# Writing the first and last quarter of a relative-position tile in two row halves, without two corners

## The diff under test

The write of a tile's first quarter becomes two transfers: rows 0 to 63 without their first 64 columns, and rows 64 to 127 in full. The write of the last quarter, which carries 128 more columns, becomes two as well: rows 0 to 63 in full, and rows 64 to 127 without their last 64 columns. The other two quarters are written as before. The semaphore of a quarter in two pieces rises by 32 instead of 16, and its four waits ask for that.

```diff
+        def landed(c):
+            return 32 if c in (0, QT - 1) else 16
...
             def write_g(n):
                 t, c = n // QT, n % QT
-                wide = CH + (P if c == QT - 1 else 0)
                 sp.wait_ge(g_copied, n + 1)
                 if c == QT - 1:
                     sp.wait_ge(tail_made, t + 1)
                 if n >= 4 * QT:
                     sp.wait_ge(added, n - 4 * QT + 1)
-                sp.dma_start(g_tab[t % 4, :, c * CH:c * CH + wide], g_sb[:, c * CH:c * CH + wide]).then_inc(g_out[c], 16)
+                first, last = c * CH, (c + 1) * CH
+                if c == 0:
+                    pieces = ((0, HD, first + HD, last), (HD, P, first, last))
+                elif c == QT - 1:
+                    pieces = ((0, HD, first, W), (HD, P, first, W - HD))
+                else:
+                    pieces = ((0, P, first, last),)
+                for r0, r1, x0, x1 in pieces:
+                    sp.dma_start(g_tab[t % 4, r0:r1, x0:x1], g_sb[r0:r1, x0:x1]).then_inc(g_out[c], 16)
...
-                sp.wait_ge(g_out[c], 16 * (t + 1))
+                sp.wait_ge(g_out[c], landed(c) * (t + 1))
...
-                    act.wait_ge(g_out[c], 16 * t)
+                    act.wait_ge(g_out[c], landed(c) * t)
...
-                    pool.wait_ge(g_out[QT - 1], 16 * j)
+                    pool.wait_ge(g_out[QT - 1], landed(QT - 1) * j)
```

More of the change, by code:

```diff
@@ L2134, in write_g @@
                     sp.wait_ge(added, n - 4 * QT + 1)
-                sp.dma_start(g_tab[t % 4, :, c * CH:c * CH + wide], g_sb[:, c * CH:c * CH + wide]).then_inc(g_out[c], 16)
+                first, last = c * CH, (c + 1) * CH
[7 more added lines that the diff above has]
+                    sp.dma_start(g_tab[t % 4, r0:r1, x0:x1], g_sb[r0:r1, x0:x1]).then_inc(g_out[c], 16)
             def read_pos(n):
                 t, c = n // QT, n % QT
-                sp.wait_ge(g_out[c], 16 * (t + 1))
+                sp.wait_ge(g_out[c], landed(c) * (t + 1))
                 if c < QT - 1:
-                    sp.wait_ge(g_out[c + 1], 16 * (t + 1))
+                    sp.wait_ge(g_out[c + 1], landed(c + 1) * (t + 1))
                 if n >= RING:
```

## What the kernel has to compute

```python
content_score = jnp.einsum('bshd,bthd->bhst', q + u_bias, k)
pos_score = jnp.einsum('bshd,thd->bhst', q + v_bias, p)
pos_score = rel_shift(pos_score)      # pad by one column, reshape, drop the first row
score = (content_score + pos_score) / np.sqrt(D)
attn = jax.nn.softmax(score, axis=-1)
ctx = jnp.einsum('bhst,bthd->bshd', attn, v)
```

## Where the time went without the edit

| | before |
|---|---|
| median of 3 runs | 4823.23 us (4813.05 to 4826.62) |
| profiled execution, its own time | 4820.66 us |
| span of its trace | 4818.9 us |
| TensorE, VectorE, ScalarE busy | 90%, 80%, 80% of the span |
| all DMA traffic | 1364.56 MB, mean 283 GB/s |
| HBM read, written | 703.33 MB, 653.33 MB |

### One profiled run, no edit

How to read it: one execution, slowest core, us unless ns; L and a number is a source line. 1 busy time by engine, 2 the same in 40 slices (tenths; PEclk the granted TensorE clock), 3 DMA queues, 4 the chain that set the end, 5 groups by cost and what they waited for, 6 DMA issues and landing times. The chain is left out here.

```text
span 4818.9 us, 128486 instructions
## 1 busy us (share of the span) xinstructions
PE 4353.8 (90%) x50824; PEld 2839.2 (59%) x50824; DVE 3869.7 (80%) x7441; ACT 3841.2 (80%) x4872; POOL 731.6 (15%) x1076
## 2 busy tenths in 40 slices
PE   7799797869999999999999999999999999969996
PEld 4477564536655556656555655655665566646674
DVE  8699555848888888888888888888888888867676
ACT  6587444649999989999999999999999999954542
POOL 3465333510000000000000000000000000002120
PEclk9899898979999999999999999999999999989998
DMA  7877234789999999999999999999999999951112
GB/s 222 212 182 177 88 104 148 249 275 349 362 365 352 359 359 357 352 365 362 352 367 360 350 351 358 357 359 356 363 350 353 367 353 351 351 207 44 35 35 70
DMA packets 506409, 1364.56 MB, mean 283 GB/s; under 512 B 55744, under 2 KB 220736, under 8 KB 500992
## 3 DMA queue, kind: packets, MB, share of 16 engines
q1 hardware_dynamic: 472896, 1304.40, 76.7%
q0 software_dynamic: 24256, 44.13, 3.4%
q10 hardware_dynamic: 8704, 8.39, 0.9%
HBM read 703.33 MB, written 653.33 MB: 282 GB/s over the span
## 5 line engine op out<-in xcount | busy, mean ns | idle before, releaser
L2310 DVE TENSOR_TENSOR f_lo<-f_t_ps,f_hi 128x512 f16<-128x512 f32 x2048 | 1317.9, 685 | 326.1 <-ACT f_hi L2365 320.5
L2356 ACT ACTIVATE f_g<-f_g_ps 128x1024 f32<-128x1024 f32 x1024 | 1050.0, 1025 | 251.8 <-PE f_g_ps L2202 244.1
L2372 ACT ACTIVATE f_s<-f_s,f_neg_max 128x1024 f32<-128x1024 f32 x1024 | 1179.4, 1152 | 14.7 <-DVE f_neg_max L2302 14.3
L2365 ACT ACTIVATE f_hi<-f_t_ps 128x1024 f16<-128x1024 f32 x1024 | 1044.5, 1020 | 7.9 <-PE f_t_ps L2251 7.9
L2295 DVE CUSTOM_DVE_ANT_0 f_s<-f_s_ps,f_s,f_run_max 128x1024 f32<-128x1024 f32 x768 | 980.3, 1276 | 86.1 <-issue 80.3
L2251 PEld LDWEIGHTS f_t_ps<-f_id,f_s 64*128 64x128 f32 x16384 | 669.9, 138 | 270.4 <-issue 186.8
L2231 PE MATMUL f_s_ps<-f_k,f_qc 128*128 128x512 f16 x2048 | 621.3, 385 | 173.1 <-DVE f_run_max L2295 151.4
L2251 PE MATMUL f_t_ps<-f_id,f_s 64*128 64x64 f32 x16384 | 709.0, 224 | 11.5 <-DVE f_lo L2310 6.2
L2263 PE MATMUL f_o_ps<-f_v,f_hi 128*128 128x129 f16 x8192 | 663.1, 223 | 0.0
L2195 PE MATMUL f_g_ps<-first_p,first_qv 128*128 128x512 f16 (+1 forms) x2240 | 617.7, 364 | 28.9 <-DMA first_p<-p_tab 20.4
L2263 PEld LDWEIGHTS f_o_ps<-f_v,f_hi 128*128 128x128 f16 x8192 | 481.4, 98 | 69.2
(11 more groups left out here) (233 smaller groups left out, 5932.8 us busy)
## 6 DMA issues: line engine op xcount, KB each, us to landing
f_s<-g_tab SPq DMA_DIRECT2D x1024, 512.0 KB, 5.9
g_tab<-f_g SPq DMA_DIRECT2D x768, 512.0 KB, 5.3
g_tab<-f_g SPq DMA_DIRECT2D x256, 576.0 KB, 5.5
qk_t<-qkv_qk_o SPq DMA_DIRECT2D x32, 512.0 KB, 4.3
q_tab<-tab_qo SPq DMA_DIRECT2D x16, 1024.0 KB, 5.1
win_q<-qk_t POOLq DMA_DIRECT2D x60, 256.0 KB, 8.9
win_v<-v_strips SPq DMA_DIRECT2D x64, 224.0 KB
v_strips<-qkv_v_o POOLq DMA_DIRECT2D x128, 88.0 KB, 4.4
```

The lines of the kernel that those rows point to most:

```text
L2310: nc.vector.tensor_tensor(by_half(lo_sb[:, n % 2])[:, half], t_ps[:, bank], by_half(hi_sb[:, n % 2])[:, half], ALU.subtract).then_inc(lo_h ...
L2356: nc.scalar.activation(g_sb[:, c * CH:(c + 1) * CH], g_ps[:], ACT.Copy).then_inc(g_copied, 1)
L2365: nc.scalar.activation(by_half(hi_sb[:, n % 2]), t_ps[:, first:second + 1:second - first], ACT.Copy).then_inc(hi_made, 1)
L2372: nc.scalar.activation(s_sb[:, n % RING], s_sb[:, n % RING], ACT.Exp, bias=neg_max[:, t % 2:t % 2 + 1], scale=sc).then_inc(exped, 1)
```

## Measured

The kernel now needs 1.7% more time.

The kernel with the split writes takes 4905.14 us (median, 4900.8 to 4908.03) against 4824.92 us for the kernel before: a ratio of 1.0169, 95% interval 1.0149 to 1.0189. It is 80 us slower, although it moves 8.4 MB less.

A forecast was written before the change was run, and what follows sets the result against it. Transfers and the compute loop were taken to bound the steady attention jointly. A bit under half of the 23.5 us for the bytes left out gave 4823 - 11 = 4812 us, 4790 to 4840 us in 8 of 10 cases.

The forecast's parts named there:

- Transfers and the compute loop bound the stretch jointly: Steady attention: DMA engines at 99% with 357 GB/s, TensorE busy 2.99 us and ScalarE 2.94 us of a 3.16 us quarter.
- a bit under half: Table writes: 8.4 MB fewer bytes, 23.5 us if DMA alone sets the pace; expected gain 11 us.
- It has room to issue them: SyncE in the steady attention: waits 1,600 us of the stretch, so it can issue two more transfers a tile.
- a part of the gain: DMA engines: 512 more transfers to finish, two of 64 rows a tile, eat some of the 23.5 us; no separate size.
- The engines get as many packets as before: DMA engines: splitting the writes leaves their packet count unchanged, only 512 more transfers to finish.
- The way to the other side: 64-row pieces use engines less evenly, land later, delay reads: 0.1 us a tile, 26 us, 4849 us; slower by over 0.3%: 0.24.

## Review

### Why the prediction was wrong

**The cause.** The forecast was a gain of 11 us. The kernel became 80 us slower because the two pieces of a quarter each read 64 neighbouring partitions of SBUF, and because there are two of them. With the split alone, at full width, it took 4923.63 us against 4824.37 (+99 us). With the same two transfers made of even and of odd rows it took 4856.51 us (+32 us). So 67 us come from where the rows lie, 32 us go with the second transfer, and the corners left out give back some 18 us. Pieces with alternate partitions but neighbouring rows of the table took 4858.65 us, the reverse 4932.59 us (4820.28 for the kernel before on that chip), so the place in SBUF counts and that in the table does not. The last quarter's packets of 4608 bytes took 191 to 192 ns on average from such pieces instead of 181 to 182.

The Trainium skill bears on this in "SBUF — State Buffer", in the section "Door 1: The DMA port swizzle (why `[64,N]` ≈ `[32,N]`)": partitions 0 to 63 are reached by 8 of SBUF's 16 DMA ports and 64 to 127 by the other 8. The 67 us agree with that, and so do the longer packets of the last quarter's pieces; no run here shows a port itself.

**How it reaches the end.** Transfers that stand in line with the pieces land later: the 512 KB writes of the two quarters left whole after 6.4 us instead of 5.4, and reads, which wait for writes, after 6.5 instead of 6.0. With even and odd rows those writes took 5.9 us, so about half of their delay goes with the neighbouring partitions. The second transfers delay the issues too: the last write of a tile and the first of the next follow each other, so SyncE makes four issues in a row of what were two, and the read of a second quarter stands behind them. From the last write to that read it was 2.2 us before, 3.2 with even and odd rows and 3.6 with the change, so most of this delay is there where the loss is 32 us, and it does not explain the 67. Reads that landed less than 0.3 us ahead of their add went from 13% to 32%. VectorE's add waited 169 us for reads in the steady attention instead of 82, and these 87 us are about the loss there (26 quarters fewer at 3.16 us, 82 us).

Point by point:

- "Transfers and the compute loop bound the stretch jointly": borne out, and asymmetric. Taking the same bytes away in one transfer gave 4819.22 us against 4824.37, a ratio of 0.9989 (0.9975 to 1.0003), while later landings cost 32 to 99 us.
- The gain of "a bit under half" of the 23.5 us that the bytes take at the measured rate: not refuted as the worth of the bytes alone. Where the writes are not split, the same bytes gave 5 us, by the interval at most 12; within the split they gave some 18 us. Why more there was not tried.
- "It has room to issue them", from SyncE's 1,600 us of waiting: true of the sum, and the wrong thing to ask. 567.8 us of it are waits for landed writes, which grew to 771.1, and the issues come in a burst, in which each took longer (median 452 ns for a write instead of 320). Two transfers of 4 KB a tile, with next to no data, took 4880.92 us, 57 us more.
- The step that failed is the price of the two more transfers of 64 rows a tile, which the forecast let eat "a part of the gain", so less than 23.5 us. It measured 99 us, 0.39 us a tile: 32 us for being two transfers, and 67 us, for which its sum had nothing, because each reads 64 neighbouring partitions.
- "The engines get as many packets as before": 8192 more of 4 bytes, of 9 ns each, an estimated 18 ns a tile on each of 16 engines, so not what cost the time.
- The way to the other side, pieces of 64 rows that land later and delay the reads, was the right chain with a quarter of its size: 0.1 us a tile, 4849 us. From its first issue a first quarter landed after 6.3 us instead of 5.6, a last one after 6.1 instead of 5.8. Its reason, engines used less evenly, was not tested; the 67 us followed the partitions that a piece reads.

What stays open is how the 32 us of the second transfer divide between SyncE's issue, the queue and the completion, and why the tiny transfers cost more than that. How the 67 us come about is shown in part: the last quarter's longer packets are an estimated 22 us of them (10.8 ns for each of 128 packets, over 16 engines if they share them evenly, in 256 tiles).

### What to carry to other kernels

Where a write from SBUF to DRAM has to be split, look at which partitions each part reads: here two transfers of 64 neighbouring rows cost 67 us more than two of 64 alternate rows with the same bytes, and one transfer of all 128 rows was 32 us faster still. Where transfers stand in line and their readers have little time in hand, price a change of the transfers by its delay of the line, not by the bytes saved: here 0.8% fewer bytes to and from the table gave 5 us, and two transfers of 4 KB a tile took 57. The wait of the engine that uses the data is the meter: here VectorE's wait for its reads rose by 87 us in a stretch that lost 82.

### What the runs showed of the hardware that was not expected

- Half a tile by alternate rows and half by neighbouring rows differ by 1.4% of the whole program (4856.51 and 4923.63 us), and only the SBUF side matters (4858.65 and 4932.59 us).
- An issue of a table write or read on SyncE took 319 ns at the least in both kernels, and more when others were issued just before: in the kernel after, those that began within 0.6 us of the one before took 673 ns on average, those over 2.5 us behind it 322 ns.
- The small packets of a further transfer are cheap for the DMA engines: the kernel after has 512 transfers and 8192 packets under 512 bytes more, 16 of 4 bytes for each transfer, of 9 ns each. Two more transfers a tile so make an estimated 18 ns a tile on each of 16 engines, against the 0.39 us that the split cost.
